# Depthwise taps on the pooled image less a pivot, with the group norm added afterwards by a nine-row product

## The chip, the cores and the metric

One Trainium2 chip, 8 cores; core i computes image i of a batch of 8. The metric is device microseconds of one execution on the slowest core.

## The reference, cut to what matters

Four layers run on one image x of 128 channels by 32x32. The first is a linear attention with two 3x3 convolutions, the second a softmax attention over 1024 positions, and the fourth a deformable convolution. The change lies in the third (L2), of which the head is:

```python
g  = group_norm(avgpool2x2(x2)) # one group
z  = w_in @ g                   # 128 rows: 64 "y", 64 "gate"
y1 = depthwise3x3(z[:64], w_dw) # zero padding
y2 = y1 * sigmoid(y1)
gate = sigmoid(z[64:])
...
```

The statistics of the norm are taken over x2, the image that leaves the softmax attention. After y2 come two linear maps (delta and value), a forward and a backward scan, the product with the gate, an output projection and an upsampling that is added to x2; the result x3 feeds the fourth layer. The kernel folds the 1x1 map into the taps, so that y1 is nine products of a 128x128 matrix `wy[k]` with shifted windows of the normalised pooled image.

## The kernel before, in words

One hand-written program for each engine (`block.tensor`, `block.vector`, `block.scalar`, `block.gpsimd`, `block.sync`). Each engine runs its list in order and waits on semaphores where it is written `wait_ge`, so an instruction that waits holds all that stands behind it on its engine. No planner is involved. Nothing is tiled over DRAM: one image fits the on-chip memory, and the layers follow one another.

The stretch that matters, by the lines of the profile:

- **Scores** (`scores`, L548): per 128 positions a product on TensorE, whose row maximum VectorE takes (`maximum`, L1057). Ahead of three of them TensorE runs two fillers each (`running`, L605): products of 512 columns whose result nobody reads.
- **Softmax in two halves** (g = 0, 1). `maxrow` (L558) turns the maxima into a row; ScalarE and VectorE copy it (L853, L1069); `transposed` (L569) forms scores again for `ACT.Exp` (L858); `values` (L577) multiplies with the values. ScalarE copies that to U (L864), `mixed` (L589) projects it, VectorE divides by the row sums (`over_sums`, L1087 and L1089), `back` (L599) transposes, and VectorE adds x1 to give x2 (L1095 for the upper sixteen rows, L1105 in two quarters for the lower).
- **Norm.** `bn_stats` of both halves (L1097, L1108); a first product with a constant 1/128 matrix (L676) gives a pivot, the mean of the upper half over the channels, and a second (L683) the moments about it. Then VectorE and ScalarE make scale and bias in a chain of one-column operations (L1121 to L1130, with ScalarE's root L870), and L1134 writes the normalised pooled image `y0` into the middle of the zero-bordered `y0p`. GpSimd has pooled x2 in two halves (L323, L325).
- **Taps.** Nine float32 products L688 of 256 columns each, which the trace records as 18 passes, then the gate product L690, three fillers, ScalarE's sigmoid of y1 (L873), VectorE's y2 (L1137), and the four delta and value products (L695, L696).
- **First products of the fourth layer.** `biases(0)` (L620) and `squeezed(0, x2)` (L626) prepare a bank for the table of the deformable convolution; they stand between the products above.
- **End.** x3 (L1169) gives the table, which goes to DRAM (L271); GpSimd then issues 72 gathers (L348) from it, and VectorE weights what they bring (L1218, L1221).

The nine taps before:

```python
            pe.wait_ge(S["y0"], 1)
            pe.wait_ge(S["wy"], 2)
            for tap in range(TAPS):
                m = mm(y1, wy[:, tap, :], y0p[:, tap // 3:tap // 3 + h2, tap % 3:tap % 3 + w2], start=tap == 0, stop=tap == TAPS - 1)
```

Of the kernel before, what the change touches and what calls it, by code (L numbers as in the profile page):

```python
# [5 lines left out]
F32 = mybir.dt.float32  # L6
F32R = mybir.dt.float32r
U32 = mybir.dt.uint32
ALU = mybir.AluOpType
# [7 lines left out]
HR = H // 2  # L17
# [39 lines left out]
def build(nc, x, first, rest, convs, table, out):  # L57
    with ExitStack() as ctx:
        def sb(name, shape, dt=F32):
            return ctx.enter_context(nc.sbuf_tensor(name, shape, dt))  # L60
# [15 lines left out]
        def bank(i, n=1):  # L76
            return psum[:, i * HALF:(i + n) * HALF]
# [62 lines left out]
        exps = [E[:, j, :] for j in range(4)] + [work[:, N + j * HALF:N + (j + 1) * HALF] for j in range(4)]  # L140
        st = sb("st", [128, 2, 6])
        mv = sb("mv", [128, 2])
        mv0 = sb("mv0", [128, 2])
        gs = sb("gs", [128, 12])
        geps = sb("geps", [128, 1])
        y0p = sb("y0p", [128, h2 + 2, w2 + 2])
        y0 = y0p[:, 1:h2 + 1, 1:w2 + 1]
        y1 = bank(4)[:, 0:NP]
# [27 lines left out]
        G = sb("G", [128, TAPS, T, 128])  # L176
# [79 lines left out]
        @block.sync  # L256
        def _(sp):
            sp.dma_start(half_of(xin, 0), half_of(x, 0)).then_inc(S["x_in"], 16)
            sp.dma_start(half_of(xin, 1), half_of(x, 1)).then_inc(S["x_in1"], 16)
            sp.dma_start(cstage[0], convs[:, 0:9 * C]).then_inc(S["c1_in"], 16)  # L260
            sp.wait_ge(S["x_in1"], 16)
            sp.dma_start(wt[:], rest).then_inc(S["wt_in"], 16)
            sp.dma_start(cstage[1], convs[:, 9 * C:18 * C]).then_inc(S["c2_in"], 16)

            tiles = table.rearrange("(t p) c -> p t c", p=QP)
            for n, (a, b) in enumerate(PIECES):
                if n == 1:
                    sp.wait_ge(S["quads_v"], 1)
                else:
                    sp.wait_ge(S["quads_a"], n // 2 + 1)  # L270
                sp.dma_start(tiles[:, a:b, :], quads[:, a:b, :]).then_inc(S["table_in"], 16)  # L271
            sp.wait_ge(S["ob"], 4)
            sp.dma_start(half_of(out, 0), half_of(res, 0)).then_inc(S["stored"], 16)
            sp.wait_ge(S["stored"], 16 * 2)

        @block.gpsimd
        def _(pool):
# [39 lines left out]
            for h in range(2):  # L317
                pool.wait_ge(S["x2"], h + 1)
                if h == 1:
                    pool.wait_ge(S["x2a"], 1)  # L320
                r = slice(HR * h, HR * h + HR, 2)
                o = slice(HR // 2 * h, HR // 2 * h + HR // 2)
                g.tensor_tensor(p1[:, o, :], x2[:, r, :], x2[:, HR * h + 1:HR * h + HR:2, :], ALU.add).then_inc(S["pooled"], 1)  # L323
                pool.wait_ge(S["pooled"], 2 * h + 1)
                g.tensor_tensor(image(p2, w2)[:, o, :], p1[:, o, 0:W:2], p1[:, o, 1:W:2], ALU.add).then_inc(S["pooled"], 1)  # L325
# [26 lines left out]
        def _(pe):  # L352
# [275 lines left out]

            for t in range(HT + 1):
# [15 lines left out]
            running(4, 3)  # L645
            for j in range(T):
                transposed(0, j)
                if j not in (1, 3, 5):
                    running(4, 1)
                if j in (1, 3):  # L650
                    scores(HT + 2 + j // 2)
                if j == 5:
                    values(0, 0)
            maxrow(1)
            values(0, 1)
            for j in range(T):
                transposed(1, j)
                if j < 2:
                    running(7, 1)
                if j == 2:  # L660
                    mixed(0, 0)
                if j == 3:
                    mixed(0, 1)
                if j == 5:
                    values(1, 0)
                if j == 6:
                    back(0, 0)
                    back(0, 1)
            values(1, 1)
            for pair in range(2):  # L670
                mixed(1, pair)


# [3 lines left out]
            biases(0)  # L677
            for pair in range(2):
                back(1, pair)
            squeezed(0, x2, False)  # L680
            running(5, 2)
            pe.wait_ge(S["dev"], 2)
            mm(bank(7)[:, 0:2], mean[:], gs[:, 0:2], start=True, stop=True).then_inc(S["gn_ps"], 1)  # L683
            running(5, 6)
            pe.wait_ge(S["y0"], 1)
            pe.wait_ge(S["wy"], 2)
            for tap in range(TAPS):
                m = mm(y1, wy[:, tap, :], y0p[:, tap // 3:tap // 3 + h2, tap % 3:tap % 3 + w2], start=tap == 0, stop=tap == TAPS - 1)  # L688
            m.then_inc(S["y1"], 1)
            mm(bank(5)[:, 0:NP], w("winG"), y0, start=True, stop=True).then_inc(S["gate_ps"], 1)  # L690
            running(6, 3)
# [11 lines left out]
            running(4, 2)  # L703
            pe.wait_ge(S["yg"], 2)
            mm(bank(0)[:, 0:NP], w("wout"), yg, start=True, stop=True).then_inc(S["z2_ps"], 1)
            running(4, 8)
# [52 lines left out]
        def _(act):  # L759
# [55 lines left out]
            act.wait_ge(S["c2_in"], 16)  # L815
# [32 lines left out]
            a_(b1row[:], bank(0)[0:1, 128:256], ACT.Copy).then_inc(S["w1c"], 1)  # L848
            act.wait_ge(S["f1T_ps"], 1)
            a_(f1T[:].rearrange("p a b -> p (a b)"), bank(5)[:, 0:T * 32], ACT.Copy).then_inc(S["f1T_sb"], 1)  # L850
            for g in range(2):
                act.wait_ge(S["nmrow_ps"], g + 1)
                a_(half_of(f2[0:1, :], g), softmax_bank(9 * g)[0:1, :], ACT.Copy).then_inc(S["nmrow"], 1)  # L853
                for j in range(T):
# [16 lines left out]
            a_(spare[:, 3:4], ones[:, 0:1], ACT.Sigmoid)  # L871
            act.wait_ge(S["y1"], 1)
            a_(es, y1, ACT.Sigmoid).then_inc(S["es"], 1)  # L873
            act.wait_ge(S["gate_ps"], 1)
            a_(gate, bank(5)[:, 0:NP], ACT.Sigmoid).then_inc(S["gate"], 1)
# [35 lines left out]
        def _(dve):  # L911
# [74 lines left out]
            v.tensor_scalar(gs[:, 9:10], vec("gnw"), 0.25, None, ALU.mult).then_inc(S["pivot"], 1)  # L986
            v.tensor_scalar(gs[:, 10:11], vec("gnw"), -1.0, None, ALU.mult).then_inc(S["pivot"], 1)
# [111 lines left out]
            v.bn_aggr(mv0[:], st[:, 0, :]).then_inc(S["stat"], 1)  # L1099
            over_sums(1, 0)  # L1100
# [245 lines left out]
```

## Time and profile before

| | us |
|---|---|
| median of 3 runs (lowest, highest) | 228.94 (228.55, 229.57) |
| the profiled execution, its own time | 227.87 |
| its slowest core (core 6), first to last instruction | 224.7 |
| its other cores | 220.0 to 224.2 |
| TensorE, VectorE, ScalarE, GpSimd busy on core 6 | 125.4, 103.1, 49.5, 92.2 |

A row of the timeline gives start, duration, engine, line, operation, what is written and read, the shape, and in brackets the engine's idle time before it and what ended that. PEld is TensorE's weight load, which is recorded apart from its pass. The chain of waits is followed back from the last instruction: start, duration, what. All rows are core 6 unless a group says otherwise.

### The profile page before, as it was taken

How to read it: one execution, taken by the hardware profiler on the slowest of the kernel's cores; microseconds unless marked ns; L12 is line 12 of the kernel's file. 1: busy time of each engine (PE TensorE's matmuls, PEld its weight loads, DVE VectorE, ACT ScalarE, POOL GpSimd, SP SyncE). 2: the span in 40 equal slices, each digit the busy share in tenths (PEclk: the TensorE clock that was granted, in tenths of full speed). 3: DMA queues.
4: the chain of work that ended last, by engine and by line, in shares of the span. 5: the costliest groups of instructions: out<-in, count | busy, mean ns of one | idle time of the engine just before them, and what ended most of it. 6: DMA issues, size and time to landing. Idle time of an engine off the chain costs nothing.

```text
span 222.1 us, 1775 instructions; the slowest of 8 cores (220.0 to 224.7 us)
## 1 busy us (share of the span) xinstructions
PE 126.7 (57%) x605; PEld 78.8 (35%) x605; DVE 103.5 (47%) x236; ACT 49.5 (22%) x100; POOL 91.9 (41%) x111
## 2 busy tenths in 40 slices
PE   6799999999999999789988102020210202021140
PEld 4667877777654655347344100000000000000010
DVE  0394462412597872460665633344433344443532
ACT  2365230210758277631024000000000000000013
POOL 9910900000000000260040678777787877778700
PEclk9999999999999999999889555555555555555555
DMA  4680000000000000000003112111111111122102
GB/s 86 218 315 3 0 1 0 3 0 0 0 1 0 0 3 0 0 0 3 0 0 106 35 51 61 48 59 49 57 59 47 59 47 59 49 57 58 48 12 94
DMA packets 4809, 9.39 MB, mean 42 GB/s; under 512 B 1344, under 2 KB 2624, under 8 KB 4672
## 3 DMA queue, kind: packets, MB, share of 16 engines
q0 software_dynamic: 2304, 4.72, 7.2%
q1 hardware_dynamic: 2064, 3.90, 5.2%
q10 hardware_dynamic: 432, 0.66, 1.3%
q8 instruction: 5, 0.08, 0.1%
q14 instruction: 4, 0.03, 0.1%
HBM read 8.16 MB, written 1.11 MB: 42 GB/s over the span
## 4 chain that ended last, share of the span: by engine, by line
PE 45%; issue 19%; POOL 15%; DVE 13%; DMA 5%; ACT 2%; SPq 0%; DVEq 0%; ACTq 0%; POOLq 0%
POOL G L348 15%; PE psum L499 6%; PE psum L465 6%; PE psum L525 4%; DVE kvt L1221 4%; DMA wa<-in_first 3%; DVE G L1218 3%; PE psum L536 2%; PE psum L605 2%; PE psum L569 2%; PE psum L548 2%; PE psum L688 2%; PE psum L577 2%; PE psum L437 1%; PE psum L358 1%
## 5 line engine op out<-in xcount | busy, mean ns | idle before, releaser
L348 POOL DMA_INDIRECT G<-quad_table,ix x72 | 68.2, 947 | 25.4 <-issue 19.2
L749 PE MATMUL psum<-E,Y 128*128 128x256 f32 x16 | 9.7, 713 | 73.4 <-issue 64.7
L1218 DVE TENSOR_TENSOR G<-G,psum 128x512 f32<-128x512 f32 (+2 forms) x20 | 12.6, 632 | 48.6 <-DMA G<-quad_table,ix 48.4
L749 PEld LDWEIGHTS psum<-E,Y 128*128 128x128 f32 x16 | 4.0, 311 | 78.5 <-issue 69.1
L323 POOL TENSOR_TENSOR work<-x 128x256 f32<-128x256 f32 x2 | 1.5, 732 | 66.9 <-DVE x L1095 62.9
L903 ACT ACTIVATE kvt<-psum,bnb,bns 128x256 f32<-128x256 f32 x1 | 0.6, 564 | 91.0 <-PE psum L749 91.0
L1221 DVE TENSOR_REDUCE kvt<-G 128x128 f32<-128x512 f32 (+2 forms) x20 | 18.6, 932 | 0.7
L499 PE MATMUL psum<-attn,c 128*128 128x512 f32 x54 | 13.4, 409 | 0.4 <-ACT attn L822 0.4
L465 PE MATMUL psum<-attn,c 128*128 128x512 f32 x54 | 13.7, 410 | 0.0
L605 PE MATMUL psum<-xs,identr 128*128 128x512 f32 x37 | 13.2, 454 | 0.0
L499 PEld LDWEIGHTS psum<-attn,c 128*128 128x128 f32 x54 | 10.2, 190 | 3.3 <-issue 0.5
L465 PEld LDWEIGHTS psum<-attn,c 128*128 128x128 f32 x54 | 10.1, 190 | 2.7
L1057 DVE TENSOR_REDUCE mx<-psum 128x1 f32<-128x1024 f32 x8 | 9.2, 1216 | 1.1 <-PE psum L548 1.1
L525 PE MATMUL psum<-x1p,wf 128*96 128x512 f32 x36 | 9.1, 410 | 0.0
L339 POOL TENSOR_TENSOR res<-x 128x512 f32<-128x512 f32 x2 | 2.6, 1300 | 14.5 <-DVE x L1169 14.5
L605 PEld LDWEIGHTS psum<-xs,identr 128*128 128x128 f32 x37 | 7.4, 208 | 2.8 <-issue 1.4
L372 PE MATMUL psum<-ones 128*128 128x256 f32 x14 | 6.6, 633 | 1.0 <-POOL rrow L280 1.0
L569 PE MATMUL psum<-f 96*128 96x512 f32 x16 | 7.1, 446 | 0.0
L525 PEld LDWEIGHTS psum<-x1p,wf 128*96 128x96 f32 x36 | 5.9, 164 | 3.0
L1045 DVE COPY Y<-psum 32x512 f32<-32x512 f32 (+3 forms) x9 | 5.9, 654 | 2.2 <-PE psum L525 2.0
L308 POOL TENSOR_TENSOR c<-G,c 128x1152 fp32r<-128x1152 f32 x1 | 2.6, 2634 | 10.1 <-ACT c L808 10.1
L836 ACT ACTIVATE Y<-psum 32x512 f32<-32x512 f32 (+3 forms) x9 | 5.0, 561 | 3.0 <-PE psum L525 2.8
(239 smaller groups left out, 234.2 us busy)
## 6 DMA issues: line engine op xcount, KB each, us to landing
wt<-in_rest SPq DMA_DIRECT2D x1, 1307.5 KB, 7.3
G<-in_convs SPq DMA_DIRECT2D x2, 576.0 KB, 8.0
G<-quad_table,ix POOLq DMA_INDIRECT x72
xin<-in_x SPq DMA_DIRECT2D x2, 256.0 KB, 6.3
wa<-in_first ACTq DMA_DIRECT2D x1, 256.0 KB, 6.3
quad_table<-work SPq DMA_DIRECT2D x1, 256.0 KB, 2.4
out_x<-res SPq DMA_DIRECT2D x1, 256.0 KB
out_x<-res ACTq DMA_DIRECT2D x1, 256.0 KB
```

What stands on the lines that cost most here:

```text
L348: pool.indirect_dma_start(G[:, k, t, :], None, table, bass.IndirectOffsetOnAxis(ap=ix[:, TAPS * t + k:TAPS * t + k + 1], axis=0)).then_inc ...
L372: mm(bank(3)[:, 0:256], ones[:], ones[:].unsqueeze(1).to_broadcast([128, 2, 128]), start=True, stop=True)
L465: m = mm(bank(banks[h]), c1[:, i, tap * C:(tap + 1) * C], attn[:, j, dy + HR * h:dy + HR * h + HR, dx:dx + W], start=n[h] == 0, stop=n[h] ...
L499: m = mm(bank(banks[h]), cw[:, i, tap * C:(tap + 1) * C], attn[:, j, dy + HR * h:dy + HR * h + HR, dx:dx + W], start=n == 0, stop=n == 26)
L525: m = mm(bank(3 * h + n)[0:96, :], wf[:, i, dx].rearrange("p y r -> p (y r)"), x1p[:, part, image_rows(h), c0:c0 + W], start=dx == 0 and p ...
L569: mm(softmax_bank(9 * g + 1 + j), f3[:, 128 * j:128 * (j + 1)], half_of(f2, g), start=True, stop=True)\
L605: mm(bank(b), identr[:], half_of(xs[:, 0, :], 0), start=True, stop=True)
L749: mm(bank(2)[:, 0:T * CB], w2d[:, k, :], flipped[k], start=k == 0, stop=k == TAPS - 1).then_inc(S["conv_ps"], 1)
L1045: v.tensor_copy(Y[s, i, to, :], image(bank(3 * h + n)[s, :], W)[:, fr, :]).then_inc(S["Yv"], 1)
L1057: v.tensor_reduce(mx[:, t:t + 1], bank(b, 2), AX_X, ALU.max).then_inc(S["mx"], 1)
L1218: v.tensor_tensor(four, four, wq[:, a:b, k, :].unsqueeze(3).to_broadcast([128, b - a, 4, CB]), ALU.mult).then_inc(S["gw"], 1)
L1221: v.tensor_reduce(part.rearrange("p (t c) -> p t c", c=CB), four.rearrange("p t g c -> p t c g"), AX_X, ALU.add)\
```

## The change

The normalised image is a(x - p) + b per channel, with p the pivot and a, b from the statistics. The taps are linear, so they can run on gnw(pool - 4p) before the statistics of the whole image are known. What the norm's remaining shift adds to y1 depends on position only through which taps fall inside the image. So nine rows of masks (one per tap), times nine rows of per-channel coefficients, add it in one product of 9 rows. The scale 0.25/sigma is put in where y1 is read.

- New input `in_masks` (9x256), one more DMA on SyncE's queue behind the weights of the second convolution; ScalarE's cast of those weights waits for both.
- `norm_columns`: for each tap the product of `wy[k]` with the two columns (gnw, gnb), and one with `winG`; ten products of 2 columns, in place of the six fillers among the scores. ScalarE copies them out (`abT`), two transposes bring them to 9 rows, ScalarE copies again (`ab9`).
- GpSimd pools the lower half in two quarters.
- `biases(0)` goes ahead of `values(1, 1)`, the pivot product ahead of `mixed(1, ...)`.
- VectorE writes `y0` as (pool - 4p) gnw in two halves, the upper ahead of `over_sums(1, 0)`.
- The taps are split by output rows: 0 to 6 (112 columns), of which two taps stand between `mixed` and `back` and seven behind `back`; 7 to 15 (144 columns) behind the moments' product L683.
- y1 ends with the nine-row product. Sigmoids take `scale=`, y2 takes the scale as a third operand. y1 moves from bank 4 to 5, the gate from 5 to 4; eight fillers between `back` and the taps go, and one after the gate.

```diff
+            def norm_columns(n):
+                for k in range(3 * n, 3 * n + 3):
+                    m = mm(bank(4)[:, 2 * k:2 * k + 2], wy[:, k, :], gnwb, start=True, stop=True)
+                if n == 2:
+                    mm(bank(4)[:, 18:20], w("winG"), gnwb, start=True, stop=True).then_inc(S["w1c_ps"], 1)
...
                 if t >= 2:
-                    running(5, 2)
+                    norm_columns(t - 2)
                 scores(t)
...
-            running(4, 3)
+            pe.wait_ge(S["w1c"], 3)
+            for i in range(2):
+                m = nc.tensor.transpose(bank(4)[0:9, 256 + 128 * i:384 + 128 * i], abT[:, i:18:2], w("ident"))
+            m.then_inc(S["w1c_ps"], 1)
+            running(1, 2)
...
+            def folded_taps(part, first_tap, last_tap):
+                r0, r1 = ((0, 7), (7, h2))[part]
+                for k in range(first_tap, last_tap):
+                    dy, dx = divmod(k, 3)
+                    mm(image(y1, w2)[:, r0:r1, :], wy[:, k, :], y0p[:, r0 + dy:r1 + dy, dx:dx + w2], start=part == 0 and k == 0, stop=False)
...
-                m = mm(y1, wy[:, tap, :], y0p[:, tap // 3:tap // 3 + h2, tap % 3:tap % 3 + w2], start=tap == 0, stop=tap == TAPS - 1)
+            pe.wait_ge(S["gn"], 3)
+            pe.wait_ge(S["c2_in"], 32)
+            mm(y1, aa, m9, start=False, stop=True).then_inc(S["y1"], 1)
+            mm(bank(4)[:, 0:NP], w("winG"), y0, start=True, stop=True).then_inc(S["gate_ps"], 1)
+            running(6, 2)
...
-            a_(es, y1, ACT.Sigmoid).then_inc(S["es"], 1)
+            a_(es, y1, ACT.Sigmoid, scale=gs[:, 11:12]).then_inc(S["es"], 1)
...
+            v.tensor_scalar(gs[:, 9:10], bank(0)[:, 0:1], 4.0, None, ALU.mult).then_inc(S["pivot"], 1)
+            v.tensor_scalar(y0[:, 0:h2 // 2, :], image(p2, w2)[:, 0:h2 // 2, :], gs[:, 9:10], vec("gnw"), ALU.subtract, ALU.mult)\
+                .then_inc(S["y0"], 1)
...
+            v.tensor_scalar(tmp9, ab9[:, 128:256], gs[0:9, 6:7], 4.0, ALU.mult, ALU.mult).then_inc(S["gn"], 1)
+            v.scalar_tensor_tensor(aa, ab9[:, 0:128], gs[0:9, 8:9], tmp9, ALU.mult, ALU.add).then_inc(S["gn"], 1)
...
-            v.tensor_scalar(y0, image(p2, w2), gs[:, 11:12], gs[:, 5:6], ALU.mult, ALU.add).then_inc(S["y0"], 1)
-            v.tensor_tensor(y2, y1, es, ALU.mult).then_inc(S["y2"], 1)
+            v.scalar_tensor_tensor(y2, y1, gs[:, 11:12], es, ALU.mult, ALU.mult).then_inc(S["y2"], 1)
```

TensorE before, from the first product behind the last values to the delta product (`xin` is U, `kvt` the divided values, `G` holds `wy`, `gs` the moments):

```order
L589 MATMUL psum<-wt,xin 128x129
L676 MATMUL psum<-mv,mean 128x1 [waits s_stat,s_zeroed]
L620 MATMUL psum<-inside,b1row 32x510 x4
L599 MATMUL psum<-wa,kvt 128x128 [waits s_x2,s_zs]
...
L683 MATMUL psum<-gs,mean 128x2 [waits s_dev]
L605 MATMUL psum<-xs,identr 128x512 x6
L688 MATMUL psum<-y0p,G 128x256 [waits s_wy,s_y0]
L688 MATMUL psum<-y0p,G 128x256 x8
L690 MATMUL psum<-y0p,wt 128x256
L605 MATMUL psum<-xs,identr 128x512 x3
```

All nine taps stand behind the moments' product and six fillers. The same stretch of TensorE in the changed kernel:

```order
L592 MATMUL psum<-wt,xin 128x129
L699 MATMUL psum<-y0p,G 128x112 [waits s_y0]
L699 MATMUL psum<-y0p,G 128x112
L602 MATMUL psum<-wa,kvt 128x128 [waits s_x2,s_zs]
...
L699 MATMUL psum<-y0p,G 128x112 x7
L629 MATMUL psum<-x,w1f 32x14x32 x2
...
L710 MATMUL psum<-gs,mean 128x2 [waits s_dev]
L699 MATMUL psum<-y0p,G 128x144 [waits s_y0]
L699 MATMUL psum<-y0p,G 128x144 x8
L715 MATMUL psum<-G 128x256 [waits s_c2_in,s_gn]
```

Half of the taps now stand ahead of the moments' product, and the coefficients are waited for by the last product alone.

VectorE in the changed kernel, from the first half's statistics to y2 (`y0p` rows are the two halves of y0, `G` rows the nine-row coefficients):

```order
L1130 BN_AGGR mv<-st 128x2 [waits s_stats]
L1132 TENSOR_SCALAR gs<-psum 128x1 [waits s_pivot_ps]
L1133 COPY gs<-psum 128x1
L1137 TENSOR_SCALAR y0p<-work,gs,wt 128x8x16 [waits s_pooled,s_pivot,s_zeroed]
L1118 RECIPROCAL rcol<-psum 128x2 [waits s_zt_ps]
...
L1156 SCALAR_TENSOR_TENSOR gs<-gs,mv 128x1 [waits s_dev]
L1158 TENSOR_SCALAR y0p<-work,gs,wt 128x8x16 [waits s_pooled]
L1162 COPY gs<-psum 128x1 [waits s_gn_ps]
...
L1168 TENSOR_SCALAR G<-G,gs 9x128 [waits s_gn_rt,s_w1c]
L1170 SCALAR_TENSOR_TENSOR G<-G,gs 9x128 [waits s_gn]
```

The pivot's three operations now stand ahead of the second half's division (L1118), and the lower half of y0 ahead of the moments' copy (L1162).

## Rows read from the trace of the kernel before

**Rows 1.** Span and granted TensorE clock of the slowest core.

```profile
core 6: 224.7 us, clock 0.769
```

**Rows 2.** Chain of waits of core 6, 84 to 123 us: start, us, what.

```profile
92.46 1.16 PE psum L589 x8
...
93.73 0.99 PE psum L620 x8
94.72 0.38 PE psum L599 x2
95.13 0.77 DVE x L1105 x2
...
97.22 0.23 DVE gs L1119
...
97.50 0.40 PE psum L683 x2
...
99.91 4.15 PE psum L688 x18
104.06 0.43 PE psum L690 x2
104.50 0.70 PE psum L605 x3
105.19 0.36 PE psum L695
```

**Rows 3.** Timeline of core 6, scores and end of softmax; last row: its chain.

```profile
72.86 0.30 PEld L548 LDWEIGHTS psum<-f 96*128 96x128 f32 x2 [0.37 <-DVE mx L1057]
...
75.58 0.43 PE L558 MATMUL psum<-identr,nm 128*65 128x128 f32 x4 [0.24 <-issue]
...
90.89 1.06 PE L577 MATMUL psum<-work,f1T 128*32 128x512 f32 x8 [0.69 <-ACT work L858]
...
73.59 0.47 PE psum L605 x2
```

**Rows 4.** Passes with narrow operands: chain at 19 us, then timeline at 119 us.

```profile
18.95 2.11 PE psum L425 x16
...
118.92 0.97 PEld L730 LDWEIGHTS psum<-wt,xin 128*128 128x128 f32 x8 [0.24 <-ACT xin L892]
118.92 1.07 PE L730 MATMUL psum<-wt,xin 128*128 128x27 f32 x8
```

**Rows 5.** Timeline of core 6, 93 to 108 us.

```profile
93.95 0.42 DVE L1089 TENSOR_TENSOR kvt<-psum,rcol 128x256 f32<-128x256 f32 x1
...
95.24 1.01 PE L626 MATMUL psum<-x,w1f 128*32 128x448 f32 x8
...
95.96 0.73 POOL L323 TENSOR_TENSOR work<-x 128x256 f32<-128x256 f32 x1 [3.98 <-DVE x L1105]
96.60 0.14 DVE L1112 COPY gs<-psum 128x1 f32<-128x1 f32 x1
...
104.10 0.39 ACT L873 ACTIVATE work<-psum 128x256 f32<-128x256 f32 x1 [3.93 <-PE psum L688]
107.12 0.48 DVE L1144 SCALAR_TENSOR_TENSOR work<-psum,wt,work 128x256 f32<-128x256 f32 x1
```

**Rows 6.** Windows: busy us by engine (instructions), granted clock, DMA; core 6, then core 5.

```profile
69.70:74.80 5.10, 5.10 (x21) 2.90 (x22) 4.35 (x4) 2.48 (x5) 0.00 (x0) 1.00 0.00 0
...
105.00:110.00 5.00, 5.00 (x42) 1.29 (x38) 3.59 (x8) 0.47 (x1) 0.00 (x0) 0.93 0.00 0
110.00:114.00 4.00, 4.00 (x15) 2.88 (x18) 2.05 (x8) 0.55 (x3) 0.12 (x1) 0.66 0.00 0
```

**Rows 7.** Chain of core 6: ends of the softmax's first half, then the first gather.

```profile
78.04 0.72 PE psum L548 x2
...
82.56 0.23 PE psum L605
...
123.37 1.17 POOL G L348
```

More of the change, by code:

```diff
@@ L54, with build @@
 AT_REST, REST_COLS = places(REST)
-def build(nc, x, first, rest, convs, table, out):
+def build(nc, x, first, rest, convs, masks, table, out):
     with ExitStack() as ctx:
@@ L144, in build @@
         gs = sb("gs", [128, 12])
+        free = Gf0[:, 7552:]
+        m9, ab9, aa, tmp9 = free[0:9, 0:256], free[0:9, 256:512], free[0:9, 512:640], free[0:9, 640:768]
+        abT = free[:, 768:788]
+        gnwb = wt[:, AT_REST["gnw"][0]:AT_REST["gnw"][0] + 2]
         geps = sb("geps", [128, 1])
@@ L263, in _ @@
             sp.dma_start(cstage[1], convs[:, 9 * C:18 * C]).then_inc(S["c2_in"], 16)
+            sp.dma_start(m9, masks).then_inc(S["c2_in"], 16)
             tiles = table.rearrange("(t p) c -> p t c", p=QP)
@@ L315, in _ @@
                                 ALU.mult).then_inc(S["wy"], 1)
[L317 to L324, printed above, removed]
+            for n, (sem, a, b) in enumerate((("x2", 0, HR), ("x2a", HR, HR + HR // 2), ("x2", HR + HR // 2, H))):
+                pool.wait_ge(S[sem], 2 if n == 2 else 1)
+                o = slice(a // 2, b // 2)
+                g.tensor_tensor(p1[:, o, :], x2[:, a:b:2, :], x2[:, a + 1:b:2, :], ALU.add).then_inc(S["pooled"], 1)
+                pool.wait_ge(S["pooled"], 2 * n + 1)
                 g.tensor_tensor(image(p2, w2)[:, o, :], p1[:, o, 0:W:2], p1[:, o, 1:W:2], ALU.add).then_inc(S["pooled"], 1)
@@ L668, in _ @@
                     back(0, 1)
+            biases(0)
             values(1, 1)
-            for pair in range(2):
-                mixed(1, pair)
             pe.wait_ge(S["zeroed"], 14)
@@ L676, in _ @@
             mm(bank(0)[:, 0:1], mean[:], mv0[:, 0:1], start=True, stop=True).then_inc(S["pivot_ps"], 1)
-            biases(0)
+            def folded_taps(part, first_tap, last_tap):
[3 more added lines that the diff above has]
+                    mm(image(y1, w2)[:, r0:r1, :], wy[:, k, :], y0p[:, r0 + dy:r1 + dy, dx:dx + w2], start=part == 0 and k == 0, stop=False)
+            for pair in range(2):
+                mixed(1, pair)
+            pe.wait_ge(S["y0"], 1)
+            folded_taps(0, 0, 2)
             for pair in range(2):
                 back(1, pair)
+            folded_taps(0, 2, TAPS)
             squeezed(0, x2, False)
-            running(5, 2)
             pe.wait_ge(S["dev"], 2)
             mm(bank(7)[:, 0:2], mean[:], gs[:, 0:2], start=True, stop=True).then_inc(S["gn_ps"], 1)
[L684 to L687, printed above, removed]
-                m = mm(y1, wy[:, tap, :], y0p[:, tap // 3:tap // 3 + h2, tap % 3:tap % 3 + w2], start=tap == 0, stop=tap == TAPS - 1)
-            m.then_inc(S["y1"], 1)
-            mm(bank(5)[:, 0:NP], w("winG"), y0, start=True, stop=True).then_inc(S["gate_ps"], 1)
-            running(6, 3)
+            pe.wait_ge(S["y0"], 2)
+            folded_taps(1, 0, TAPS)
+            pe.wait_ge(S["gn"], 3)
[3 more added lines that the diff above has]
+            running(6, 2)
             pe.wait_ge(S["y2"], 1)
@@ L848, in _ @@
             a_(b1row[:], bank(0)[0:1, 128:256], ACT.Copy).then_inc(S["w1c"], 1)
+            act.wait_ge(S["w1c_ps"], 3)
+            a_(abT, bank(4)[:, 0:20], ACT.Copy).then_inc(S["w1c"], 1)
             act.wait_ge(S["f1T_ps"], 1)
@@ L871, in _ @@
             a_(spare[:, 3:4], ones[:, 0:1], ACT.Sigmoid)
+            act.wait_ge(S["gn"], 4)
             act.wait_ge(S["y1"], 1)
-            a_(es, y1, ACT.Sigmoid).then_inc(S["es"], 1)
+            a_(es, y1, ACT.Sigmoid, scale=gs[:, 11:12]).then_inc(S["es"], 1)
+            act.wait_ge(S["gn"], 5)
             act.wait_ge(S["gate_ps"], 1)
-            a_(gate, bank(5)[:, 0:NP], ACT.Sigmoid).then_inc(S["gate"], 1)
+            a_(gate, bank(4)[:, 0:NP], ACT.Sigmoid, scale=gs[:, 11:12], bias=gs[:, 10:11]).then_inc(S["gate"], 1)
             act.wait_ge(S["dv_ps"], 1)
@@ L1099, in _ @@
             v.bn_aggr(mv0[:], st[:, 0, :]).then_inc(S["stat"], 1)
+            dve.wait_ge(S["pivot_ps"], 1)
+            v.tensor_scalar(gs[:, 9:10], bank(0)[:, 0:1], 4.0, None, ALU.mult).then_inc(S["pivot"], 1)
+            v.tensor_copy(gs[:, 4:5], bank(0)[:, 0:1]).then_inc(S["pivot"], 1)
+            dve.wait_ge(S["zeroed"], 10)
+            dve.wait_ge(S["pivot"], 1)
+            dve.wait_ge(S["pooled"], 2)
+            v.tensor_scalar(y0[:, 0:h2 // 2, :], image(p2, w2)[:, 0:h2 // 2, :], gs[:, 9:10], vec("gnw"), ALU.subtract, ALU.mult)\
+                .then_inc(S["y0"], 1)
             over_sums(1, 0)
@@ L1339 @@
     dc = nc.dram_tensor("in_convs", convs.shape, F32, kind="ExternalInput").ap()
+    masks = np.zeros((3, 3, h2 + 2, w2 + 2), np.float32)
+    for dy in range(3):
+        for dx_ in range(3):
+            masks[dy, dx_, 2 - dy:2 - dy + h2, 2 - dx_:2 - dx_ + w2] = 1.0
+    masks = np.ascontiguousarray(masks[:, :, 1:h2 + 1, 1:w2 + 1].reshape(TAPS, NP))
+    dm = nc.dram_tensor("in_masks", masks.shape, F32, kind="ExternalInput").ap()
     table = nc.dram_tensor("quad_table", (QT * QP, 128), F32, kind="Internal").ap()
     do = nc.dram_tensor("out_x", (C, N), F32, kind="ExternalOutput").ap()
-    build(nc, dx, df, dr, dc, table, do)
-    r = run(nc, [{"in_x": x[i], "in_first": first, "in_rest": rest, "in_convs": convs} for i in range(CORES)],
+    build(nc, dx, df, dr, dc, dm, table, do)
+    r = run(nc, [{"in_x": x[i], "in_first": first, "in_rest": rest, "in_convs": convs, "in_masks": masks} for i in range(CORES)],
             core_ids=list(range(CORES)))
```

43 lines of the change are left out of this document (26 added, 17 removed).

## Prediction

> **What bounds the kernel now.** I read the cores first: core 6 is the slowest with 224.7 us [rows 1], and its profiled execution took 227.87 us, 3.2 us of which lie around the span. Then the chain of waits, which tells what the end hangs on. Between 92.5 and 105.2 us it runs on TensorE and VectorE in turn [rows 2]: the projection L589, four products of the fourth layer (L620) that happen to stand ahead of the transposes L599, the additions L1105, then nearly 2 us of statistics to the moments' product at 97.50, 2 us of one-column operations to the start of the taps at 99.91, and the taps themselves, 4.15 us with nothing beside them. Everything behind follows from y1: the delta product at 105.19, and in the end the first of 72 gathers at 123.37 [rows 7], which set the rest at their own pace. So what y1 gains, the end gains. Third I read the score stage in the timeline, as the change puts work there, and last the windows with the clock.
>
> **Price of a pass.** A float32 product counts as two passes. At 256 columns 18 passes take 4.15 us, 0.231 each [rows 2]. At 130 columns L425 takes 2.11 us for 16, 0.132 each, and at 27 columns L730 1.07 us for 8, 0.134 with its end, its weight loads 0.97 us, 0.121 each [rows 4]. So a narrow pass is bounded by its weight load. I take 0.135 for 112 and 2 columns, and 0.145 for 144 (130 to 256 columns interpolate to 0.143). The ends are 0.121, and 0.20 (L683: 0.40 us for two passes that stand alone [rows 2]); a series without waits is nearest to L425 and L730.
>
> **Scores.** Six fillers go, 0.47 us a pair [rows 3]; ten products of 2 columns come, 20 passes: three products 0.81, the last four 1.08. Each turn has 0.37 us in which TensorE waits for the maximum, and 0.24 us of waiting stand ahead of L558 [rows 3]. The first two turns take 0.34 more than before, within the 0.37; the third 0.61, 0.24 too much, which the wait ahead of L558 covers. The covers are used up to the last tenth, two transposes replace a filler, and ScalarE gets two short copies, the second (9x256, no dearer than L873's 0.39 [rows 5]) while TensorE makes the first product of `transposed`. I charge 0.15 us; ends 0, and 1.2 with passes of 0.20 (4.0 - 1.41 of fillers - 1.35 of waits).
>
> **`biases(0)` ahead of `values(1, 1)`.** Its 0.99 us [rows 2] go into the 0.69 us for which TensorE waits for the last exponential [rows 3]: late by 0.30 at most, by nothing if the values' products, on other column groups, start beside it. I take 0.15. Together 0.30 late at U.
>
> **Between `mixed` and x2** (times without that 0.30). L589 ends at 93.62; two taps, four passes, 0.54: 94.16. L599 could start there instead of at 94.72, but its second pair needs L1089, which ends at 94.37 [rows 5]: 94.42, and 94.72 when it leaves TensorE. From its end by 0.41 (94.72 to 95.13) and an addition of 0.38 (half of 0.77), x2 is complete at about 95.36 instead of 95.90 [rows 2]. The early half of y0 must not hold VectorE: the pivot product now runs beside ScalarE's copy to U, and the two scalars (0.14 each like L1112 [rows 5]) and 128 columns (about 0.30, between that and L1089's 0.42 for 256) end near 92.9, before L589 ends at 93.62 and the second division can go on. If this cover went it would cost those 0.58 at most.
>
> **TensorE's queue up to y1.** From 94.72: seven taps, 14 x 0.135 = 1.89, to 96.61; `squeezed(0)` 1.01 [rows 5], to 97.62; L683 in a series, two passes, 0.27, to 97.89. The moments are ready earlier: L1119 ended at 97.45, less 0.54, less the pivot's copy of 0.06, makes 96.85; the lower half of y0 adds 0.30, 97.2. GpSimd's two quarters (0.73 for L323 before [rows 5], now halved, and the same for L325) end near 96.5. So TensorE, not VectorE, is what is late. Nine taps of 144 columns: 18 x 0.145 = 2.61, to 100.50. The nine-row product: 2 x 0.231, to 100.96. Its coefficients come from a copy, two small operations, the root, and two nine-row operations, 0.14 to 0.30 each, ready near 99.4, with 1 us to spare. With the 0.30 from above y1 ends at 101.26 instead of 104.06: **2.80 us** earlier.
>
> **y1 to delta.** Before 1.13 us, of which a third filler was the last [rows 2]. Now ScalarE 0.39, VectorE 0.48 (three operands, as L1144 [rows 5]), and waits of 0.16: 1.03. The gate product and two fillers, 0.43 + 0.47, are done by then. 0.10 us gained.
>
> **At no cost:** the DMA of the masks (9 KB, in a queue whose last load ScalarE casts behind the linear attention, and which then waits for the table), GpSimd's additional instructions (behind them it clears and fills a weight tile and waits for x3), and the sigmoids' scale (operands of the same instructions).
>
> **Sum:** 227.87 - 2.80 - 0.10 = 225.0 for the profiled execution. The median of the runs before stands 1.07 above it, so 228.94 - 2.9 = **226.0** is the forecast. With the cheap ends (14 x 0.014 + 18 x 0.024, and no 0.30) the gain is 3.8, 225.1.
>
> **Rivals.**
>
> *Weight loads don't run beside passes.* Then a pass of n columns costs 0.121 + 0.110 n / 256, which gives 0.231 at 256: 0.169 for 112 columns, 0.183 for 144. Fourteen passes cost 0.48 more and 18 cost 0.68 more, a gain of 1.7: **227.2**. Against it: the same formula asks 0.177 at 130 columns, and L425 took 0.132 [rows 4].
> The Trainium skill, "TensorE: Matmul & The Clock Gate", Part 3, section "The mechanism", states such a rule: loads overlap passes under way only where the row group differs, and all taps use all rows. By that rule the sum would be this rival's 227.2 instead of 226.0; the trace disagrees with it, with 0.132 against 0.177.
>
> *The score stage pays.* If each two-column pass costs L683's 0.20, the scores end 1.2 us late instead of 0.15: gain 1.85, **227.1**. For it: such products have no stream to hide a load behind. Against it: L730, at 27 columns, has little either.
>
> *The clock falls once.* Core 5 shows that TensorE loses its clock without a pause: busy 5.00 of 5.00 us and then 4.00 of 4.00, granted 0.93 and 0.66 [rows 6]. That is 14% of 5.0 and 68% of 4.0 at the low level of 1.2 GHz, 3.4 us, after 64-row, 32-column and one-row products. In the score stage six full-width fillers become two-column products, and the clock that is 1.00 there [rows 6] may fall. 3.4 us at half speed on a chain of TensorE work lose 1.7: gain 1.2, **227.7**. Against it: behind 92 us the change adds full-height products.
>
> *Slower: the clock stays low through the softmax's first half.* From 78.04 to 82.79 the chain is TensorE without a break [rows 7]: 4.75 us that become 9.5. 228.9 - 2.9 + 4.75 = **230.8**. It decides from 2.9 us of such work, 5.8 us at half speed. For it: the same rows 6. Against it: the fall on core 5 lasted 3.4 us, and the softmax's products are full.
>
> *It doesn't do what it says:* a wait that I don't see keeps y1 or the gathers where they are, **228.9**. Against it: in the chain each step between y1 and the gathers is released by the one before.
>
> **Chances.** The forecast (a gain of 1.9 to 3.8) 0.74; the score stage 0.08; weight loads 0.05; one fall of the clock 0.06; the long fall 0.04; nothing 0.03. About 0.5% (1.15 us, 227.8) is what a measurement of this kernel can tell from no change. Faster takes the forecast, the score stage, the loads and half of the one fall, since that price lies at the border: 0.90. Same: the other half and nothing, 0.06. Slower: the long fall, 0.04. The range goes from the cheap ends less the 0.39 by which the lowest run before lay under its median, 224.7, to one fall of the clock, 227.7.
>
> **What would show it.** Right: 18 tap passes of 0.13 to 0.15 us behind L683 and 14 between transposes and `squeezed`; y1 about 3 us earlier against the start; VectorE's lower half of y0 before the moments' product; clock 1.00 from 70 to 100 us; the gathers as long as before. Wrong: passes of 0.17 or more; maxima that wait for scores between 71 and 77 us; `values(1, 1)` late by over 0.3 us; the nine-row product waiting for its coefficients, which would put the norm's chain back on the path; a granted clock below 1 before 100 us.

## The result and the profile after

The changed kernel took 227.6 us, the median of 20 runs (225.55 to 231.62); the kernel before 228.35 (20 runs, 227.24 to 230.93). The ratio is 0.994, with a 95% interval of 0.9912 to 0.9968: some 1.4 us faster, where 2.9 were forecast, and 0.1 us inside the upper end of the range. The ratio goes by the executions in the faster of two states that every kernel here shows (14 of the 20 of the changed kernel); by the medians of all runs the gain is 0.75 us. At 0.6% it lies at the border of what can be told from no change. The time is near that of the rival "the clock falls once", 227.7.

The profiled execution took 230.49 us. Its slowest core, 6, spans 228.7 us, mostly because it alone had a granted clock of 0.86 between 20 and 45 us, in a convolution that the change doesn't touch. So the rows are those of core 0 (222.8 us) unless another is named.

First the windows of core 0 through the score stage: busy us by engine with the instructions in brackets (PE, PEld, DVE, ACT, POOL), granted clock, DMA.

```profile
70.00:73.00 3.00, 3.00 (x21) 2.35 (x20) 2.74 (x3) 2.01 (x5) 0.00 (x0) 1.00 0.00 0
73.00:75.00 2.00, 2.00 (x15) 1.55 (x15) 1.97 (x3) 0.19 (x1) 0.00 (x0) 1.00 0.00 0
75.00:76.00 1.00, 0.92 (x13) 0.73 (x12) 0.34 (x3) 0.47 (x2) 0.00 (x0) 1.00 0.00 0
76.00:77.00 1.00, 1.00 (x5) 0.60 (x5) 0.97 (x2) 0.50 (x1) 0.00 (x0) 0.65 0.00 0
77.00:79.00 2.00, 2.00 (x7) 1.61 (x6) 1.99 (x2) 0.73 (x2) 0.00 (x0) 0.50 0.03 8
79.00:80.00 1.00, 1.00 (x5) 0.76 (x4) 0.00 (x0) 0.74 (x2) 0.00 (x0) 0.64 0.00 0
```

TensorE is busy but for 0.08 us, and from 76 to 80 us it has lost its clock. (1 - 0.65) / 0.5 + 2.0 + (1 - 0.64) / 0.5 makes 3.4 us at the low level of 1.2 GHz. All eight cores show such a fall between 72 and 86 us; before, the granted clock was 1.00 on every core from 20 to 105 us. On core 2 there is no pause at all ahead of the fall, and on core 6 the fall is twice as long, some 6.8 us with its two ends. Two windows of core 2, then the middle of the fall on core 6:

```profile
70.00:75.00 5.00, 5.00 (x39) 3.94 (x37) 4.90 (x6) 1.89 (x5) 0.00 (x0) 1.00 0.00 0
75.00:76.00 1.00, 1.00 (x8) 0.93 (x7) 0.17 (x1) 0.55 (x2) 0.00 (x0) 0.52 0.00 0
...
78.00:84.00 6.00, 6.00 (x23) 4.31 (x24) 3.92 (x6) 2.12 (x5) 0.00 (x0) 0.50 0.01 3
```

Now the timeline of core 0 (start, us, engine, line, operation):

```profile
68.47 1.02 PE L539 MATMUL psum<-Y,wt 96*32 96x512 f32 x2
...
72.21 0.73 PE L638 MATMUL psum<-wt,G 128*128 128x2 f32 x6
72.80 0.71 PE L551 MATMUL psum<-f 96*128 96x512 f32 x2
...
75.96 0.95 PE L551 MATMUL psum<-f 96*128 96x512 f32 x2
...
77.98 0.63 PE L572 MATMUL psum<-f 96*128 96x512 f32 x1
...
80.41 0.40 PE L572 MATMUL psum<-f 96*128 96x512 f32 x1
...
81.94 1.06 PE L580 MATMUL psum<-E,f1T 128*32 128x512 f32 x8
...
92.47 1.06 PE L580 MATMUL psum<-work,f1T 128*32 128x512 f32 x8
...
95.95 0.97 DVE L1144 TENSOR_TENSOR x<-psum,x 128x256 f32<-128x256 f32 x2
...
98.00 1.06 POOL L330 MEMSET Y<- 128x1152 f32 x1
...
98.40 0.75 DVE L1158 TENSOR_SCALAR y0p<-work,gs,wt 128x128 f32<-128x128 f32 x1
...
99.21 1.85 POOL L335 COPY Y<-wt 32x288 f32<-32x288 f32 x4
...
100.14 0.51 DVE L1168 TENSOR_SCALAR G<-G,gs 9x128 f32<-9x128 f32 x1 [0.43 <-ACT gs L901]
...
100.69 0.50 DVE L1170 SCALAR_TENSOR_TENSOR G<-G,gs 9x128 f32<-9x128 f32 x1
...
102.40 0.47 ACT L905 ACTIVATE work<-psum,gs 128x256 f32<-128x256 f32 x1 [0.84 <-PE psum L715]
```

The two-column products do what they were counted to do; the same score product (L551) takes 0.71 us at 72.80 and 0.95 at 75.96, and a product of `transposed` (L572) 0.63 in the fall and 0.40 behind it. From the end of L539 (69.49) the first values product (L580) starts 12.45 us later, at 81.94, where before it was 10.93. The same two rows of core 6 of the kernel before, where it is 10.91:

```profile
68.66 1.02 PE L536 MATMUL psum<-Y,wt 96*32 96x512 f32 x2
...
80.59 1.06 PE L577 MATMUL psum<-E,f1T 128*32 128x512 f32 x8
```

The chain of waits of core 0 of the changed kernel, from the last values to the delta product (start, us, what), answers to [rows 2]:

```profile
92.55 1.04 PE psum L580 x8
...
96.02 0.44 PE psum L602 x2
96.46 1.55 PE psum L699 x14
98.01 0.94 PE psum L629 x8
98.95 0.31 PE psum L710 x2
99.26 2.41 PE psum L699 x18
101.68 0.62 PE psum L715 x2
...
103.44 0.43 PE psum L721
```

The statistics are gone from the chain, which is TensorE's queue from 96.02 to y1 at 102.30: the tail behind the values (from their end to the delta product) got shorter as meant.

So I cut the kernel in two, for this result and for every experiment: from the end of the last product ahead of the scores (`psum<-Y,wt`) to the first and to the last values product, and from the end of that to the delta product. Medians of the cores, in us (the experiments follow below; of number 4, core 4 is left out; of 2 and 3, where the cores differ, the first two columns give their range). The ratio is that of the times, each to runs of the kernel before beside it:

| kernel | to first values | to end of values | from there to delta | sum | time, ratio to before |
|---|---|---|---|---|---|
| before | 10.93 | 22.29 | 13.16 | 35.45 | 1 |
| changed | 12.43 | 24.02 | 9.91 | 33.93 | 0.994 |
| experiment 1 | 10.97 | 22.57 | 9.91 | 32.48 | 0.9868 |
| experiment 2 | 12.2 to 13.7 | 23.6 to 25.0 | 13.17 | | 1.0096 |
| experiment 3 | 12.1 to 13.3 | 23.5 to 24.7 | 13.17 | | 1.0087 |
| experiment 4 | 10.97 | 22.57 | 11.59 | 34.16 | 1.0009 |
| experiment 5 | 10.97 | 22.34 | 9.90 | 32.24 | 0.9914 |
| experiment 6 | 10.97 | 22.57 | 9.90 | 32.47 | 0.988 |
| experiment 7 | 10.98 | 22.35 | 9.49 | 31.84 | 0.9877 |
| experiment 8 | 10.97 | 22.57 | 9.49 | 32.06 | 0.9814 |

The tail gained 3.25 us, and the stretch of the scores and the softmax gave 1.73 back; the difference, 1.5, is about the gain that was timed (1.4). The 1.73 are 1.50 ahead of the first values product and 0.23 behind it.

### The profile page after: what moved, and what is told of

The parts are those of the page before. It is cut to its first block, busy times and chain, and to the rows that moved or that the text cites. A ratio compares the mean times of both kernels' runs of the same rounds, so it can differ in the third digit from the quotient of the medians.

```text
span 228.7 us, 1838 instructions; the slowest of 8 cores (219.7 to 228.7 us)
## 1 busy us (share of the span) xinstructions
PE 133.4 (58%) x631; PEld 85.9 (38%) x631; DVE 105.3 (46%) x239; ACT 50.4 (22%) x102; POOL 91.9 (40%) x113
## 4 chain that ended last, share of the span: by engine, by line
PE 47%; issue 23%; DVE 19%; DMA 5%; ACT 2%; POOL 1%; SPq 0%; ACTq 0%; DVEq 0%; POOLq 0%
DVE kvt L1264 8%; PE psum L468 7%; PE psum L502 6%; DVE G L1261 6%; PE psum L528 4%; DMA wa<-in_first 3%; PE psum L551 2%; PE psum L572 2%; PE psum L539 2%; DVE E L1267 2%; PE psum L361 2%; PE psum L608 2%; PE psum L580 2%; PE psum L699 2%; PE psum L629 2%
## 5 line engine op out<-in xcount | busy, mean ns | idle before, releaser
L326 POOL TENSOR_TENSOR work<-x 128x128 f32<-128x128 f32 (+1 forms) x3 | 1.6, 543 | 71.9 <-DVE x L1126 68.7
L468 PE MATMUL psum<-attn,c 128*128 128x512 f32 x54 | 15.4, 448 | 0.0
L502 PE MATMUL psum<-attn,c 128*128 128x512 f32 x54 | 13.4, 409 | 0.4 <-ACT attn L848 0.4
L468 PEld LDWEIGHTS psum<-attn,c 128*128 128x128 f32 x54 | 11.4, 216 | 3.0
L502 PEld LDWEIGHTS psum<-attn,c 128*128 128x128 f32 x54 | 10.2, 190 | 3.3 <-issue 0.5
L608 PE MATMUL psum<-xs,identr 128*128 128x512 f32 x21 | 8.8, 498 | 0.0
L572 PE MATMUL psum<-f 96*128 96x512 f32 x16 | 7.6, 476 | 0.0
L551 PE MATMUL psum<-f 96*128 96x512 f32 x16 | 6.6, 510 | 0.0
L629 PE MATMUL psum<-x,w1f 128*32 128x320 f32 (+4 forms) x48 | 5.0, 499 | 1.3 <-DVE x L1212 1.3
```

The source lines that it names most:

```text
L468: m = mm(bank(banks[h]), c1[:, i, tap * C:(tap + 1) * C], attn[:, j, dy + HR * h:dy + HR * h + HR, dx:dx + W], start=n[h] == 0, stop=n[h] ...
L502: m = mm(bank(banks[h]), cw[:, i, tap * C:(tap + 1) * C], attn[:, j, dy + HR * h:dy + HR * h + HR, dx:dx + W], start=n == 0, stop=n == 26)
L551: m = mm(bank(b + h), f2[:, 128 * t:128 * (t + 1)], half_of(f3, h), start=True, stop=True)
L572: mm(softmax_bank(9 * g + 1 + j), f3[:, 128 * j:128 * (j + 1)], half_of(f2, g), start=True, stop=True)\
L629: m = mm(out, w1f[:, 32 * g:32 * g + 32], img[:, rows, :], start=False, stop=stop)
```

## Experiments

The theory after the result: the six fillers that the change took out had kept the clock, and two-column products don't. The rival: the score stage pays for the work itself, by passes, waits, or PSUM and ScalarE traffic that the change brought.

The expectations call the kernels by labels: e1 is experiment 1, e4 is experiment 5, e6 is experiment 6. Their "sel products" are the `psum<-Y,wt` ones ahead of the scores.

**1. The same ten products, streaming 112 columns.** Only their width changes: the two columns are repeated 56 times, and what the next product doesn't overwrite is read by nobody.

```diff
-                    m = mm(bank(4)[:, 2 * k:2 * k + 2], wy[:, k, :], gnwb, start=True, stop=True)
+                    m = mm(bank(4)[:, 2 * k:2 * k + 112], wy[:, k, :], gnwb.unsqueeze(1).to_broadcast([128, 56, 2]), start=True, stop=True)
                 if n == 2:
-                    mm(bank(4)[:, 18:20], w("winG"), gnwb, start=True, stop=True).then_inc(S["w1c_ps"], 1)
+                    mm(bank(4)[:, 18:130], w("winG"), gnwb.unsqueeze(1).to_broadcast([128, 56, 2]), start=True, stop=True).then_inc(S["w1c_ps"], 1)
```

> The changed kernel with one edit: the ten two-column products among the scores stream their two columns 56 times over (112 columns a pass; the first two columns of each are kept), so passes, weights and order stay as they are. Theory 'lost clock' (TensorE's clock falls behind the scores because six 512-column fillers became two-column products): granted clock 1.00 between 75 and 82 us, the stretch from the end of the sel products (L539) to the end of the second half's values (L580) shorter by about 1.5 us than in the changed kernel (24.0 to about 22.5), time about 1.5 us below the changed kernel, ratio to before about 0.988. Rival 'the score stage pays for passes and copies' (the passes, the two transposes, the nine-row copy and its wait are what is late): clock or not, the stretch stays at 24 us and the time at the changed kernel's, 0.994.

It took 225.44 us, ratio 0.9868 (0.9842 to 0.9894): 3.0 us faster than before, although each of those products now does more. Core 6 of this kernel, the timeline and then the windows as above:

```profile
70.60 4.62 DVE L1088 TENSOR_REDUCE mx<-psum 128x1 f32<-128x1024 f32 x4 [1.11 <-PE psum L551]
...
72.55 0.82 PE L638 MATMUL psum<-wt,G 128*128 128x112 f32 x6
...
76.29 0.73 PE L551 MATMUL psum<-f 96*128 96x512 f32 x2
...
77.55 0.40 PE L572 MATMUL psum<-f 96*128 96x512 f32 x1
```

```profile
70.00:73.00 3.00, 3.00 (x20) 2.27 (x20) 2.40 (x3) 2.35 (x5) 0.00 (x0) 1.00 0.00 0
73.00:75.00 2.00, 2.00 (x16) 1.68 (x14) 2.00 (x2) 0.19 (x1) 0.00 (x0) 1.00 0.00 0
75.00:76.00 1.00, 1.00 (x13) 0.82 (x12) 0.56 (x3) 0.14 (x1) 0.00 (x0) 1.00 0.00 0
76.00:80.00 4.00, 3.91 (x21) 2.60 (x19) 3.73 (x4) 3.05 (x7) 0.00 (x0) 1.00 0.02 4
```

Six passes take 0.82 us instead of 0.73, and the clock stays 1.00, on all eight cores up to 102 us. The first values product is back at 10.97 us. So the work itself costs 0.04 (10.97 against 10.93). VectorE hides it: it takes the first four maxima without a break, in 4.62 us here and in the kernel before. The clock costs 1.2 to 1.5 us on seven cores (12.18 to 12.45 in the changed kernel) and 2.7 on core 6 (13.66), where the fall was longer. The rival falls.

**2 and 3. The kernel before, with the fillers replaced by the two-column products, and with the fillers taken out.** Neither uses the products' result (`norm_columns` here writes a bank that nobody reads); nothing of the norm or the taps changes.

```diff
                 if t >= 2:
-                    running(5, 2)
+                    norm_columns(t - 2)
```

> The kernel before with one edit: the six fillers among the scores become the ten two-column products (their results are not used); no copies, no transposes, nothing else of the change. Theory 'lost clock': granted clock near 0.5 for some 3 us between 75 and 82 us on most cores, the stretch from the end of L536 to the end of the last values longer by about 1.5 us (22.3 to about 23.8), ratio about 1.006. Rival 'copies and transposes': nothing changes, 22.3 us, ratio 1.000.

```diff
-                if t >= 2:
-                    running(5, 2)
                 scores(t)
```

> The kernel before without the six fillers among the scores, nothing in their place. Theory 'lost clock': as in the run with the columns, the clock falls behind the scores and the stretch is about 1.5 us longer, ratio about 1.006. Rival 'the weight loads of the two-column products are what costs': the stretch stays at 22.3 us or gets shorter, ratio 1.000 or less.

230.61 us, ratio 1.0096 (1.0062 to 1.0129), and 230.62 us, 1.0087 (1.0057 to 1.0117): slower by 2 us, both alike. The windows of core 7, of the one with the products and then of the one without:

```profile
70.00:74.00 4.00, 4.00 (x30) 3.31 (x29) 4.00 (x4) 1.72 (x4) 0.00 (x0) 1.00 0.00 0
74.00:78.00 4.00, 4.00 (x20) 3.05 (x21) 3.07 (x6) 0.97 (x2) 0.00 (x0) 0.65 0.02 4
```

```profile
70.00:74.00 4.00, 3.10 (x12) 1.50 (x11) 2.90 (x4) 2.72 (x6) 0.00 (x0) 1.00 0.00 0
74.00:78.00 4.00, 3.60 (x18) 2.47 (x17) 2.54 (x5) 0.81 (x2) 0.00 (x0) 0.57 0.00 0
```

All cores of both have a granted clock of 0.50 to 0.84 between 74 and 78 us, and the values end 23.5 to 25.0 us behind the start, instead of 22.3. On three cores of the one and four of the other the fall is about twice as long as on the rest, and there the first values product is late by 2.3 to 2.7 us, instead of by 1.2 to 1.5. In the windows above, ahead of the fall, TensorE was busy 4.00 of 4.00 us in the one and 3.10 in the other. In this stage a product of two columns was worth no more to the clock than none, though the busy column shows it as full work.

**4. What the split of the taps is worth.** Experiment 1, with all nine taps on 256 columns behind the moments' product.

```diff
-                r0, r1 = ((0, 7), (7, h2))[part]
+                r0, r1 = 0, h2
...
-            pe.wait_ge(S["y0"], 1)
-            folded_taps(0, 0, 2)
...
-            folded_taps(0, 2, TAPS)
...
-            folded_taps(1, 0, TAPS)
+            folded_taps(0, 0, TAPS)
```

> The kernel of e1 with all nine taps in one group of 256 columns behind the moments' product, none ahead of it. If the split is what takes the taps off the path, y1 ends about 1.1 us later against the end of the values than in e1 (18 passes of 0.231 instead of 0.135 behind the moments, less the 1.6 us of early passes, which then no longer delay the moments' product); if the fold alone (no wait for the coefficients) is the whole gain, less than 0.3 us.

228.44 us, ratio 1.0009 (0.9978 to 1.0041). The chain of core 0 (y0's lower half, the taps, the nine-row product), then the taps in that of core 4:

```profile
96.96 0.68 DVE y0p L1155
...
97.68 4.15 PE psum L699 x18
101.83 0.64 PE psum L712 x2
```

```profile
96.95 7.17 PE psum L699 x18
```

On seven cores y1 comes 1.68 us later than in experiment 1 (1.1 was expected), and the taps wait for y0. Against the kernel before, the tail is still 1.57 us shorter (11.59 against 13.16): that much came without the split. On core 4 the same 18 passes take 7.17 us, with a granted clock of 0.50 from 97 to 102 us. In the statistics TensorE now waits 1.1 us ahead of the moments' product (1.13 on core 0, 1.14 on core 4), and the eight fillers that stood around it before went with the change. So the split is worth 1.7 us of the tail. In time it is worth more (0.9868 against 1.0009, 3.2 us), and core 4 with its lost clock is the slowest core of the profile (225.8 us). That the first group of taps keeps the clock there, in the place of the fillers, is likely but not shown. Why core 4 alone lost its clock, with the same wait as core 0, stays open.

**5. `biases(0)` and `squeezed(0)` behind the projection's product.** Experiment 1 with both taken out of the chain, in place of six of the eight fillers there.

```diff
-            biases(0)
             values(1, 1)
...
-            squeezed(0, x2, False)
...
-            running(5, 8)
+            biases(0)
+            squeezed(0, x2, False)
+            running(5, 2)
```

> The kernel of e1 with the fourth layer's first products (biases and squeeze of the first chunk) taken from between the softmax and the taps and put behind the output projection, in place of six of its eight fillers. Theory 'TensorE's queue sets y1': the last values end 0.24 us earlier against the sel products (22.57 to 22.33), and the 0.94 us of the squeeze leave the queue ahead of the moments' product. If the queue alone bounds, y1 ends 0.9 us earlier against the values; rival 'VectorE's lower half of y0 (0.75 us beside GpSimd's clearing of the weight tile) is late anyway': 0.3 us or less. Time below e1 by 0.3 to 1.1 us.

226.78 us, ratio 0.9914 (0.9877 to 0.995): not 0.3 to 1.1 us faster than experiment 1, as expected, but rather slower (the intervals overlap). The values end 0.23 us earlier (22.34): that was the cost of `biases(0)`, forecast as 0.15. But the second part is no shorter, 9.90 against 9.91, though 0.94 us of TensorE work had left it: now VectorE's lower half of y0 comes last. Chain of core 0:

```profile
94.78 0.69 DVE y0p L1158
...
95.51 2.48 PE psum L698 x18
```

And the fillers were missed once more. Core 4, windows behind the delta product:

```profile
106.00:110.00 4.00, 4.00 (x20) 1.26 (x20) 2.01 (x7) 0.55 (x3) 0.00 (x0) 0.50 0.00 0
110.00:114.00 4.00, 4.00 (x18) 1.08 (x22) 2.35 (x4) 0.00 (x0) 2.59 (x2) 0.50 0.00 0
```

Behind delta, TensorE has products of one row (`biases`) and products with weights of 32 columns (`squeezed`), and cores 0, 1 and 4 lose the clock; there the first gather comes 19.7 to 21.4 us behind the delta product instead of 17.9.

**6. The fillers between the narrow products instead.** Experiment 1, with `biases(2)` and `squeezed(2)` moved behind the projection and the fillers spread among them.

```diff
-            for c in (1, 2):
-                biases(c)
-                squeezed(c, x2, False)
-            running(5, 2)
+            running(5, 3)
+            biases(1)
+            squeezed(1, x2, False)
+            running(5, 5)
...
-            running(5, 8)
+            biases(2)
+            squeezed(2, x2, False)
+            running(5, 3)
```

> The kernel of e1 with the last chunk's biases and squeeze moved from between the delta products and the output projection to behind it, and fillers of the same length in their place. Theory 'narrow products lose the clock behind y1 on some cores': granted clock 1.00 from 100 to 112 us on all cores, the stretch from the delta product to x3 7.8 us on all of them (in e1 8.3 to 8.7 on three of eight), time below e1 by up to 0.5 us, if the slowest core is one of those; otherwise equal to e1, 0.987.

225.32 us, ratio 0.988 (0.9826 to 0.9933). The granted clock is 1.00 on all cores to 114 us, and from delta to x3 all eight need 7.80 us, where three cores of experiment 1 needed 8.3 to 8.7. The time is that of experiment 1 within the intervals: the slowest core in the profile of experiment 1, core 6, had not been one of the three.

**7. GpSimd's clearing and filling of the weight tile moved ahead of the pooling.** On top of experiment 5.

```diff
+            pool.wait_ge(S["f_ps"], 6)
...
             for n, (sem, a, b) in enumerate((("x2", 0, HR), ("x2a", HR, HR + HR // 2), ("x2", HR + HR // 2, H))):
```

The first line stands ahead of the memset and its copies, which now stand ahead of the loop.

> The kernel of e4 with GpSimd's clearing and filling of the weight tile moved ahead of its pooling (it now waits for the sel products). Rival of e4 'VectorE's lower half of y0 is slowed by GpSimd': that operation falls from 0.75 to 0.35 us, as its upper half takes, and y1 ends 0.4 us earlier than in e4; if it stays at 0.75, GpSimd is not the reason.

225.84 us, ratio 0.9877 (0.9824 to 0.993). The timeline of core 0, VectorE and GpSimd:

```profile
69.14 1.06 POOL L324 MEMSET Y<- 128x1152 f32 x1 [41.84 <-PE psum L541]
...
96.26 0.34 DVE L1160 TENSOR_SCALAR y0p<-work,gs,wt 128x128 f32<-128x128 f32 x1
...
97.66 0.27 DVE L1170 TENSOR_SCALAR G<-G,gs 9x128 f32<-9x128 f32 x1 [0.43 <-ACT gs L903]
97.97 0.34 DVE L1172 SCALAR_TENSOR_TENSOR G<-G,gs 9x128 f32<-9x128 f32 x1
```

With the memset at 69.14 us the lower half of y0 takes 0.34 us instead of 0.76 in experiment 5, and the nine-row operations 0.27 and 0.34 instead of 0.32 and 0.50 (0.51 and 0.50 in the changed kernel). The second part falls from 9.90 to 9.49: what had come last in experiment 5 was VectorE, slowed by GpSimd. Two cores (2 and 3) still lost the clock behind delta.

**8. Put together**: experiment 6, GpSimd's tile early as in 7, and `squeezed(0)` behind the projection's product, ahead of `biases(2)`; `biases(0)` stays ahead of the values. The cut is against experiment 6, without GpSimd's lines:

```diff
-            squeezed(0, x2, False)
...
-            biases(2)
+            squeezed(0, x2, False)
+            biases(2)
             squeezed(2, x2, False)
-            running(5, 3)
+            running(5, 1)
```

> The kernel of e6 (wide products among the scores, fillers behind the delta products) with GpSimd's weight tile made ahead of its pooling and the first chunk's squeeze behind the output projection; its biases stay ahead of the last values. If queue and VectorE both bound y1, as e4 and e7 together say, y1 ends 8.34 us behind the last values (8.76 in e1 and e4); if the fillers between the delta products and the projection keep the clock also with the longer narrow stretch behind it, the granted clock is 1.00 to 112 us and the delta products stand 7.8 us ahead of x3 on all cores. Time 0.4 us below e1 and e6, about 224.9; a clock that falls behind the projection, as in e4, would give it back.

224.85 us, ratio 0.9814 (0.9765 to 0.9864). It is faster than the kernel before by 3.4 us in the two parts of the table and by 4.3 as timed (3.1 to 5.4), and faster than the changed kernel, whose interval (0.9912 to 0.9968) lies above. Its core 3, windows:

```profile
70.00:82.00 12.00, 11.91 (x73) 8.16 (x72) 10.26 (x11) 7.38 (x16) 2.74 (x5) 1.00 0.01 1
...
106.00:112.00 6.00, 5.94 (x48) 1.97 (x40) 4.46 (x12) 0.56 (x4) 1.05 (x1) 1.00 0.00 0
```

The clock holds from 70 to 112 us, on the two stretches left out as well, and all eight cores need 7.80 us from delta to x3.

## Why the prediction was right about the tail and wrong about the scores

**The step that failed is the term for the scores**, 0.15 us with ends of 0 and 1.2. It set 20 passes against six fillers and the waits, that is TensorE's time against TensorE's time. In those terms it was generous: the ten products cost 0.04 us even at 112 columns (experiment 1), and at 2 columns their passes take 0.095 us in the chain (0.57 for six), not 0.135. What it left out is what the fillers held up. Without them the clock falls, which costs 1.2 to 1.5 us on seven cores and 2.7 on core 6: the upper end of the term or more, from a cause that the term doesn't know. The forecast's 226.0 missed the time by 1.6 us for that reason; it lies in the range only because the rival of the clock had set the upper end.

**The rival "the clock falls once" is what happened**, and its numbers held on seven cores: 3.4 us at half speed, against 3.4 on core 0; 1.7 us lost, against 1.2 to 1.5 (where the rest went isn't shown); a gain of 1.2 us, against 1.4. That 227.7 and 227.6 agree so well is in part luck, since the cores differ: on core 6 the fall lasted 6.8 us and cost 2.7, which comes near the rival "the clock stays low", without its 4.75 us. The falling clock had a chance of 0.06. For it stood core 5 in [rows 6], a fall with TensorE busy all the time. What I put against it, the full-height products behind 92 us, has no bearing on a fall at 76 us, and the fall came on 8 of 8 cores. The mechanism had been seen; the chance was too small.

**A busy engine lost its clock.** Ahead of its fall, core 2 of the changed kernel was busy 5.00 of 5.00 us; core 6 of experiment 1 was so too (3.00 of 3.00 and 2.00 of 2.00), and only the first fell from 2.4 to 1.2 GHz. The Trainium skill ("TensorE: Matmul & The Clock Gate", Part 1, section "What's actually happening") has the gate follow how busy the engine has been. By the busy column alone this trace doesn't agree with it.

**The tail**, from the end of the values to delta, was forecast to shrink by 2.80 + 0.30 + 0.10 = 3.20 us and shrank by 3.25, in part by errors that cancel:

- x2 complete: forecast 3.41 us behind the values (95.36 against 91.95 in the profile of before); measured 3.39 (96.92, the end of L1144, against 93.53).
- Passes: 0.111 us for 112 columns (1.55 / 14) and 0.134 for 144 (2.41 / 18), against 0.135 and 0.145. That is 0.34 + 0.20 us cheaper, and the first is below the cheap end of 0.121. So a narrow pass isn't bounded by the 0.121 us that I had taken for its weight load; at 2 columns it takes 0.095. The rival "weight loads don't run beside passes" asked 0.169 and 0.183, and the trace disagrees with its rule.
- The nine-row product took 0.62 instead of 0.46, the moments' product 0.31 instead of 0.27.
- VectorE was to be ready 0.7 us ahead of TensorE at the second group of taps. It was ready 0.1 ahead (98.40 + 0.75 against 99.26), since GpSimd's memset runs beside it (experiment 7). The nine-row operations, forecast at 0.30 or less, took 0.5 each, and their end at 101.19 left 0.5 us of the margin of 1 us, up to the end of the last pass at 101.67.
- From y1 to delta a gain of 0.10 was forecast. It is a loss of 0.08 (1.06 before, 1.14 now): the sigmoid with a scale, which was put at no cost, takes ScalarE 0.47 us against 0.39 [rows 5]. The 1.13 us taken for before was too long, as the chain shows the delta product only from the end of the filler before it; the instruction itself starts 1.06 us behind y1.

**`biases(0)`** cost 0.23 us, by experiment 5, inside the bound of 0.30; I had taken 0.15.

**The sum**: 3.25 of the tail, less 0.04 for the scores and 0.23 for `biases(0)`, makes 3.0 us, which experiment 1 showed (3.0, against 2.9 forecast); less the clock's 1.5, what the changed kernel gained. From delta to x3 nothing changed on cores that kept their clock: 7.79 us to its first instruction before and after.

## What to carry to other kernels

Work that nobody reads may be holding TensorE's clock: before you replace it with useful work, look at the granted clock of the stretch with the fillers taken out, and cost their loss as half speed on the chain behind them, for 3.4 us here and on some cores for 6.8. Useful products took over that office when they were made wide: here 112 columns in place of 2 cost 0.09 us for six passes and gave 1.5 us back. And where a chain becomes shorter, look at what a neighbour engine happens to run beside its new last step.

## What the runs showed of the hardware

- TensorE's granted clock fell to 0.50 behind a series of two-column products among the scores (changed kernel, eight of eight cores; without a pause in its busy time on core 2, 5.00 of 5.00 us). It also fell behind products of one row and products with weights of 32 columns after delta (0.50 for 8 us on core 4 in experiment 5, busy 8.00 of 8.00).
- A float32 pass on 128 rows of weights, in a series, took 0.095 us at 2 streamed columns, 0.111 at 112, 0.134 at 144 and 0.231 at 256 [rows 2].
- A 128x128 VectorE operation took 0.34 us, and 0.75 beside GpSimd's memset of 128x1152; a nine-row one 0.27 and, beside GpSimd's copies, 0.51.
